# A recommendation tower on one core: the order of Gram and layer steps rewritten, and the dense part of the first layer read from its own tile

## The chip, the cores and the metric

The kernel runs on one core of one Trainium2 chip. The metric is device time in microseconds (us) for one execution; lower is better. A core has five engines with instruction streams of their own: TensorE (PE in the rows; its weight loads are PEld), VectorE (DVE), ScalarE (ACT), GpSimd (POOL) and SyncE (SP, which here only issues transfers). They meet through semaphores. SBUF is the on-chip memory, PSUM the eight banks into which TensorE writes.

## The reference, cut to what matters

```python
e = jnp.stack([tbl_0[ids[:, 0]], ..., tbl_25[ids[:, 25]]], axis=1)      # (512, 26, 128)
combined = jnp.concatenate([dense[:, None, :], e], axis=1)              # (512, 27, 128)
interactions = jnp.einsum('bfd,bgd->bfg', combined, combined)           # one Gram matrix a row
z = jnp.concatenate([dense, interactions[:, iu, ju]], axis=1)           # upper triangle, 351 pairs
h = jnp.concatenate([z, dense], axis=1)                                 # 607 columns
h = jnp.maximum(h @ W_top1 + b_top1, 0.0)                               # 607 -> 512
h = jnp.maximum(h @ W_top2 + b_top2, 0.0)                               # 512 -> 256
y = h @ W_top3                                                          # 256 -> 1
```

All values are fp32. There are 512 rows of the batch. Nine of the 26 tables have 1,000 rows, the other seventeen 1,250 to 125,000.

## The kernel before, in words

The batch is cut into four tiles of 128 rows. For each tile the kernel needs the 27 feature vectors of a row as columns, 128 values deep: `emb_t[128, tile, row, slot]`, with 32 slots (27 used) for each row.

**Getting the features.** The nine small tables are loaded whole by SP, and their rows are picked by a product with a one-hot matrix, for all 512 rows at once ("hot" steps, `h` in the table of the order). ACT and DVE build the one-hot matrices, PE multiplies (lines 533 and 536), ACT copies the result into `emb_t` (line 376). The rows of the seventeen other tables are gathered by 68 indirect transfers that POOL issues (line 335); PE transposes them group by group, five groups a tile (line 549, `g0` to `g4`; `g0` begins with the dense features), into one of two PSUM banks that alternate, and ACT or DVE copies the bank into `emb_t` (lines 394 and 395, or 470 and 471). For tiles 1 to 3 ACT copies groups 0, 2 and 4, DVE groups 1 and 3; for tile 0 DVE copies groups 0 and 2.

**Gram.** PE makes the Gram matrices of a tile in two halves of 64 rows (`u0`, `u1`; line 565). ACT and DVE copy each half into `z`, eight copies each (lines 403 and 479). `z` has two buffers for four tiles.

**Layers.** Layer one has four output blocks of 128 columns. A block is the dense part (`x_part`, line 516, weights `w_x`, moving operand the dense features of the tile) and the pair part (`l0` to `l3`, line 594), accumulated in PSUM, then ReLU on ACT into `h1_t` (line 410). For tiles 0 and 1 eight small transfers on SP's queue (lines 311 and 313) fold `z` so that a block takes four products instead of seven. `x` steps hold the dense parts of blocks 0 and 1; those of blocks 2 and 3 go with `l2` and `l3` and wait until the ReLU has read block 0 or 1, since all blocks of a tile share banks 6 and 7. Layer two (`e`, line 605) needs all four blocks, ACT and DVE finish one half of it each (lines 418 and 488); layer three (`y`, lines 613 and 615) leaves a value a row, which ACT copies out (line 422).

**What sets the order.** Each engine runs its stream strictly in the order of a hand-written table of words, `ORDER` (line 29): PE, ACT and DVE each walk through the same list of steps and issue their own part. A step that waits on an engine holds everything behind it on that engine. Groups of tile t+1 are spread between the layer steps of tile t, and layer one of tile t stands behind the Gram of the same tile:

```python
    "u0-1 y1 g0 x2 l0:2 g1 l1:2 g2 l2:2 g3 l3:2 e2 g4 y2",
    "u0-1 x3 l0-3:3 e3 y3",
```

Of the kernel before, what the change touches and what calls it, by code (L numbers as in the profile page):

```python
# [9 lines left out]
ACT = mybir.ActivationFunctionType  # L10

P = 128
# [9 lines left out]
def features(group):  # L22
# [4 lines left out]


ORDER = [
    "h h g0 h g1 h g2 h g3 h g4 h h h",  # L30
    "u0 g0 u1 g1 g2 g3 g4",
    "u0-1 g0 x0 l0:0 l1:0 g1 l2:0 l3:0 g2 e0 g3 y0 x1 l0:1 l1:1 g4 l2:1 l3:1 e1",
    "u0-1 y1 g0 x2 l0:2 g1 l1:2 g2 l2:2 g3 l3:2 e2 g4 y2",
    "u0-1 x3 l0-3:3 e3 y3",
]


def plan_steps():
    steps, hots = [], 0
    for t, line in enumerate(ORDER, -1):  # L40
        for word in line.split():
            kind, what = word[0], word[1:]
            what, _, tile = what.partition(":")
            first, _, last = what.partition("-")
            for n in range(int(first or 0), int(last or first or 0) + 1):
                if kind == "h":
                    steps.append(("hot", 0, hots))
                    hots += 1
                else:
                    steps.append({"g": ("group", t + 1, n), "u": ("gram", t, n), "l": ("l1", int(tile or 0), n),  # L50
                                  "e": ("end", n), "y": ("y", n), "x": ("x", n)}[kind])
    return steps


def dlrm_tower(nc, dense, ids, tables, w1, b1, w2, b2, w3, out):
# [3 lines left out]
    T = B // P  # L59
# [26 lines left out]
    steps = plan_steps()  # L86
# [3 lines left out]
    def bank_of(s):  # L90
        return banked.index(s) % 2
# [16 lines left out]
    def depth(k):  # L108

        return ONES_AT + 1 if k == NQ - 1 else P  # L110
# [24 lines left out]
    with ExitStack() as ctx:  # L135
        def sb(name, shape, dt=F32):
            return ctx.enter_context(nc.sbuf_tensor(name, shape, dt))
# [7 lines left out]
        x_rows = sb("x_rows", [P, T, D])  # L145
        rows = sb("rows", [P, T, len(gathered), D])
        emb_t = sb("emb_t", [P, T, P, SLOTS])
        z = sb("z", [P, 2, NQ, P])
        w_pair = sb("w_pair", [P, NQ, N1])
        w_fold = sb("w_fold", [P, KF, N1])  # L150
        w_x = sb("w_x", [P, N1])
# [12 lines left out]
        hot = sb("hot", [P, OHB, B], F32R)  # L164
        away = sb("away", [P, 2, B])
        h1_t = sb("h1_t", [P, 2, NB, P])
        w_xb = h1_t[:, 1].rearrange("p c b -> p (c b)")
        h2_t = sb("h2_t", [P, N2 // P, P])
        y = sb("y", [1, P, T])
# [3 lines left out]
        ROT, GRAM, H = 0, 2, 6  # L173
# [71 lines left out]

        Y_PS = ps[:, H, BK - P:BK]

        def block_ps(c):
            return ps[:, H + c % 2, c // 2 * P:(c // 2 + 1) * P]

        def group_copies(s):
            _, t, g = s
            m = 0
            for f0, n in GROUPS[g]:
                yield (emb_t[:, t, :, f0:f0 + n],
                       ps[:, ROT + bank_of(s), m * P:(m + n) * P].rearrange("p (f b) -> p b f", f=n))
                m += n

        block = ctx.enter_context(nc.Block())
# [80 lines left out]
        @block.scalar  # L340
        def _(act):
            act.dma_start(x_rows[:], dense.rearrange("(p t) d -> p t d", p=P)).then_inc(x_in, 16)

            act.wait_ge(zeros_ready, 1)
            nc.scalar.copy(w_pair[:].rearrange("p k n -> p (k n)"),
                           zeros[:].to_broadcast([P, NQ * N1])).then_inc(w_pair_zeroed, 1)

            def split_hi(n):
                act.wait_ge(tab_in[n], 32)
                if n >= SPLIT:  # L350
                    act.wait_ge(hot_used, (n - SPLIT + 1) * R8)
                nc.scalar.copy(tab_hi[0:RP, n % SPLIT], tab[0:RP, n % RAW]).then_inc(hi_ready, 1)

            def build_hots(n):
                act.wait_ge(ids_bc_act, n + 1)
                if n == 0:
                    act.wait_ge(row_no_ready, 1)
                for m, c in enumerate(ACT_CHUNKS):
                    a = n * len(ACT_CHUNKS) + m
                    if a >= 2:  # L360
                        act.wait_ge(hot_act, a - 1)
                    nc.scalar.activation(away[0:RP, a % 2], ps[0:RP, IDA + n % 2, :], ACT.Abs,  # L362
                                         bias=neg_row[0:RP, c:c + 1]).then_inc(away_ready, 1)
                for m, c in enumerate(ACT_CHUNKS):
                    a = n * len(ACT_CHUNKS) + m
                    k = n * R8 + c
                    act.wait_ge(away_ready, a + 1)
                    if k >= OHB:
                        act.wait_ge(hot_used, k - OHB + 1)
                    nc.scalar.activation(hot[0:RP, k % OHB], away[0:RP, a % 2], ACT.Relu, bias=1.0,  # L370
                                         scale=-1.0).then_inc(hot_act, 1)

            def store_hot(s):
                _, _, n = s
                act.wait_ge(hot_used, (n + 1) * R8)
                nc.scalar.copy(emb_t[:, :, :, ONEHOT[n]],  # L376
                               ps[:, ROT + bank_of(s), :].rearrange("p (t b) -> p t b", t=T)).then_inc(stored_act, 1)

            split_hi(0)
            build_hots(0)  # L380
            split_hi(1)
            for s in steps:
                if s[0] == "hot":
                    n = s[2]
                    if n + 1 < NH:
                        build_hots(n + 1)
                    store_hot(s)
                    if n + 2 < NH:
                        split_hi(n + 2)
                elif s[0] == "group" and stored_by_act(s):  # L390
                    act.wait_ge(group_ps, s[1] * NG + s[2] + 1)
                    copies = list(group_copies(s))
                    for dst, src in copies[:-1]:
                        nc.scalar.copy(dst, src)
                    nc.scalar.copy(*copies[-1]).then_inc(stored_act, 1)  # L395
                elif s[0] == "gram":
                    _, t, u = s
                    act.wait_ge(gram_ps, t * NU + u + 1)
                    if u == 0 and t >= 2:
                        wait_z_free(act, t)  # L400
                    for q, src, dst in z_copies(t, u):
                        if act_stores(q):
                            last = nc.scalar.copy(dst, src)  # L403
                    last.then_inc(z_act, 1)
                elif s[0] == "l1":
                    _, t, c = s
                    if c == 0 and t >= 2:
                        act.wait_ge(l2_ps, 2 * (t - 1))
                    act.wait_ge(l1_ps, t * NB + c + 1)
                    nc.scalar.activation(h1_t[:, t % 2, c], block_ps(c), ACT.Relu).then_inc(h1_ready, 1)  # L410
                elif s[0] == "end":
                    t = s[1]
                    if t == 0:
                        act.wait_ge(small_in, 32)
                    act.wait_ge(l2_ps, 2 * t + 1)
                    if t >= 1:
                        act.wait_ge(y_ps, t)
                    nc.scalar.activation(h2_t[:, 0], h2_ps(0), ACT.Relu, bias=b_2[:, 0:1]).then_inc(h2_act, 1)
                elif s[0] == "y":
                    t = s[1]  # L420
                    act.wait_ge(y_ps, t + 1)
                    nc.scalar.copy(y[:, :, t], Y_PS[0:1]).then_inc(y_ready, 1)
# [68 lines left out]
        def _(pe):  # L491
# [21 lines left out]
            def x_part(t, c):  # L513
                if t * NB + c >= 2:
                    pe.wait_ge(h1_ready, t * NB + c - 1)
                nc.tensor.matmul(block_ps(c), w_x[:, c * P:(c + 1) * P], emb_t[:, t, :, 0], start=True, stop=False)  # L516

            pe.wait_ge(ids_t_ready, 1)
            broadcast_ids(0)
# [1 line left out]
            for s in steps:  # L521
# [47 lines left out]
                elif s[0] == "x":  # L569
# [6 lines left out]
                        pe.wait_ge(w_fold_in, 16 * (NCOL - 4 * KF + 2))  # L576
                    if t == ND:
                        pe.wait_ge(w_pair_in, 16 * (NCOL + 1))
                    if t >= 1:
                        pe.wait_ge(y_ready, t)  # L580
                    x_part(t, 1)
                    x_part(t, 0)
                elif s[0] == "l1":
# [7 lines left out]
                        wait_z(pe, (t + 1) * NU)  # L591
                    weights, nk = (w_fold, KF) if t < ND else (w_pair, NQ)
                    for k in range(nk):
                        last = nc.tensor.matmul(block_ps(c), weights[0:depth(k), k, cols], z[0:depth(k), t % 2, k, :],  # L594
                                                start=False, stop=k == nk - 1)
                    last.then_inc(l1_ps, 1)
                elif s[0] == "end":
                    t = s[1]
                    if t == 0:
                        pe.wait_ge(w_2_in, 16)  # L600
                    for m in range(N2 // P):
                        for c in range(NB):
                            if m == 0:
                                pe.wait_ge(h1_ready, t * NB + max(c + 1, NB - 1))
                            last = nc.tensor.matmul(h2_ps(m), w_2[:, c, m * P:(m + 1) * P], h1_t[:, t % 2, c],  # L605
                                                    start=c == 0, stop=c == NB - 1)
                        last.then_inc(l2_ps, 1)
# [29 lines left out]
```

## Time and profile before

| | |
|---|---|
| median of three runs | 208.81 us (205.89 to 209.12) |
| the profiled execution: time, span of its instructions | 208.81 us, 207.0 us |
| PE busy | 121.4 us, 59% |
| PEld busy | 101.9 us, 49% |
| DVE busy | 80.6 us, 39% |
| ACT busy | 79.0 us, 38% |
| POOL busy | 66.3 us, 32% |
| mean granted clock of TensorE | 0.794 of full speed |
| shares of the chain that ended last | PE 48%, unknown 21%, issue 16%, ACT 6%, DVE 6% |

The profiled execution is the median run itself. The busy shares are means over two stages that differ. Up to about 126 us the features are collected, and PE waits for long stretches; from 126.83 us on, Grams and layers run, and PE is the engine that has the most to do. The time after the last instruction and around the span is 208.81 - 207.0 = 1.8 us.

### The profile page before, as it was taken

The numbers are of one execution on the slowest core, as the hardware profiler recorded it, in microseconds if no ns is written. First come the engines' busy times: TensorE is split into PE (matmuls) and PEld (weight loads), VectorE is DVE, ScalarE is ACT, GpSimd is POOL, SyncE is SP. The second block draws the span as 40 slices with busy tenths as digits, with TensorE's granted clock in tenths as the row PEclk, the third lists the DMA queues.
The fourth block names the chain that finished last, engine by engine and source line by source line (L and its number), as shares of the span: only waits on it lengthen the run. The fifth ranks groups of instructions, "written<-read, shape, count | busy, mean of one in ns | idle before, by whom it ended". The sixth has DMA issues, their size and how long they took to land.

```text
span 207.0 us, 2681 instructions
## 1 busy us (share of the span) xinstructions
PE 121.4 (59%) x1038; PEld 101.9 (49%) x1038; DVE 80.6 (39%) x152; ACT 79.0 (38%) x157; POOL 66.3 (32%) x75
## 2 busy tenths in 40 slices
PE   1799007700029020000499997669999939995895
PEld 0376005400026010000366786559989939984894
DVE  3798146211004001011679993926520371109000
ACT  7855115101030030100749872936632390239111
POOL 3777747777778677771000000000000000000000
PEclk9999855875557955555579999966999996999589
DMA  6487622622112711110075000000000000000000
GB/s 191 119 251 205 173 65 55 175 56 51 52 51 72 229 42 51 51 51 25 0 232 181 13 0 3 0 7 7 2 8 3 0 3 0 0 5 0 3 0 0
DMA packets 6304, 12.58 MB, mean 61 GB/s; under 512 B 2545, under 2 KB 3157, under 8 KB 6163
## 3 DMA queue, kind: packets, MB, share of 16 engines
q1 hardware_dynamic: 3971, 7.68, 12.5%
q0 software_dynamic: 2176, 4.46, 7.9%
q10 hardware_dynamic: 144, 0.26, 0.5%
q8 instruction: 8, 0.13, 0.3%
q14 instruction: 5, 0.04, 0.1%
HBM read 11.27 MB, written 0.00 MB: 54 GB/s over the span
## 4 chain that ended last, share of the span: by engine, by line
PE 48%; another core or an unknown queue 21%; issue 16%; ACT 6%; DVE 6%; DMA 2%; ACTq 0%
PE ps L594 11%; PE ps L533 9%; PE ps L536 8%; PE ps L565 7%; DVE z L479 5%; PE ps L605 3%; PE ps L516 3%; PE ps L549 3%; DMA ids_i<-in_ids_dram 2%; ACT emb_t L376 2%; PE ps L503 1%; ACT z L403 1%; ACT hot L370 1%; PE ps L506 1%
## 5 line engine op out<-in xcount | busy, mean ns | idle before, releaser
L335 POOL DMA_INDIRECT rows<-in_tbl_dram,ids_i x68 | 65.5, 963 | 27.0 <-issue 23.6
L533 PE MATMUL ps<-hot,tab_hi 125*128 125x512 f32 x72 | 34.3, 476 | 56.1 <-issue 32.1
L452 DVE TENSOR_SCALAR hot<-ps,row_no 125x512 fp32r<-125x512 f32 x54 | 37.6, 745 | 66.5 <-remote 49.0
L533 PEld LDWEIGHTS ps<-hot,tab_hi 125*128 125x128 f32 x72 | 16.8, 234 | 62.5 <-issue 34.0
L536 PE MATMUL ps<-hot,tab_lo 125*128 125x512 f32 x72 | 32.9, 457 | 0.7 <-issue 0.7
L370 ACT ACTIVATE hot<-away 125x512 fp32r<-125x512 f32 x18 | 10.9, 627 | 46.7 <-remote 24.4
L479 DVE COPY z<-ps 32x112 f32<-32x112 f32 (+1 forms) x64 | 21.8, 341 | 13.1 <-PE ps L565 12.2
L403 ACT COPY z<-ps 32x112 f32<-32x112 f32 (+1 forms) x64 | 21.9, 342 | 11.8 <-PE ps L565 11.0
L565 PE MATMUL ps<-emb_t 128*64 128x52 f32 x512 | 18.6, 240 | 2.7 <-ACT emb_t L376 1.2
L565 PEld LDWEIGHTS ps<-emb_t 128*64 128x64 f32 x512 | 18.0, 157 | 3.7 <-ACT emb_t L395 1.8
L594 PE MATMUL ps<-z,w_pair 128*128 128x128 f32 (+1 forms) x112 | 17.9, 328 | 2.9 <-DVE z L479 2.9
L594 PEld LDWEIGHTS ps<-z,w_pair 128*128 128x128 f32 (+1 forms) x112 | 17.7, 244 | 3.4 <-ACT z L403 3.3
L536 PEld LDWEIGHTS ps<-hot,tab_lo 125*128 125x128 f32 x72 | 16.5, 229 | 4.8 <-issue 1.2
L549 PE MATMUL ps<-ident,rows 128*128 128x128 f32 x68 | 11.5, 286 | 12.0 <-issue 9.2
L376 ACT COPY emb_t<-ps 128x512 f32<-128x512 f32 x9 | 9.5, 1057 | 19.3 <-issue 12.6
L549 PEld LDWEIGHTS ps<-ident,rows 128*128 128x128 f32 x68 | 8.0, 146 | 14.1 <-issue 14.1
L410 ACT ACTIVATE h_t<-ps 128x128 f32<-128x128 f32 x16 | 4.3, 278 | 25.4 <-PE ps L594 25.4
L395 ACT COPY emb_t<-ps 128x512 f32<-128x512 f32 (+2 forms) x12 | 7.6, 629 | 16.0 <-remote 14.2
L488 DVE TENSOR_SCALAR h_t<-ps,b 128x128 f32<-128x128 f32 x4 | 1.4, 351 | 27.5 <-PE ps L605 27.5
L516 PE MATMUL ps<-emb_t,w_x 128*128 128x128 f32 x32 | 9.3, 400 | 3.8 <-issue 3.2
L362 ACT ACTIVATE away<-ps,neg_row 125x512 f32<-125x512 f32 x18 | 11.3, 681 | 0.4 <-PE ps L506 0.4
L441 DVE TENSOR_TENSOR tab_lo<-tab,tab_hi 125x1024 fp32r<-125x1024 f32 x9 | 11.0, 1217 | 0.1
(42 smaller groups left out, 88.2 us busy)
## 6 DMA issues: line engine op xcount, KB each, us to landing
tab<-in_tbl_dram SPq DMA_DIRECT2D x9, 448.0 KB
rows<-in_tbl_dram,ids_i POOLq DMA_INDIRECT x68
w_fold<-w_pair SPq DMA_DIRECT2D x1, 1024.0 KB
w<-in_W_top_dram SPq DMA_DIRECT2D x1, 512.0 KB
tab<-in_tbl_dram SPq DMA_DIRECT2D x9, 52.0 KB
x_rows<-in_r_dense_features_dram ACTq DMA_DIRECT2D x1, 256.0 KB, 3.1
w_x<-in_W_top_dram SPq DMA_DIRECT2D x1, 256.0 KB
h_t<-in_W_top_dram SPq DMA_DIRECT2D x1, 256.0 KB
```

Source lines behind the costliest of these rows:

```text
L335: pool.indirect_dma_start(out=rows[:, t, gathered.index(f), :], out_offset=None, in_=tables[f - 1], in_offset=bass.IndirectOffsetOnAxis(id ...
L370: nc.scalar.activation(hot[0:RP, k % OHB], away[0:RP, a % 2], ACT.Relu, bias=1.0, scale=-1.0).then_inc(hot_act, 1)
L376: nc.scalar.copy(emb_t[:, :, :, ONEHOT[n]], ps[:, ROT + bank_of(s), :].rearrange("p (t b) -> p t b", t=T)).then_inc(stored_act, 1)
L403: last = nc.scalar.copy(dst, src)
L452: nc.vector.tensor_scalar(hot[0:RP, k % OHB], ps[0:RP, IDV + n % 2, :], row_no[0:RP, c:c + 1], None, ALU.is_equal).then_inc(hot_dve, 1)
L479: last = nc.vector.tensor_copy(dst, src)
L516: nc.tensor.matmul(block_ps(c), w_x[:, c * P:(c + 1) * P], emb_t[:, t, :, 0], start=True, stop=False)
L533: nc.tensor.matmul(bank, tab_hi[0:RP, n % SPLIT, c], one_hot, start=c == 0, stop=False)
L536: nc.tensor.matmul(bank, tab_lo[0:RP, n % SPLIT, c], one_hot, start=False, stop=c == R8 - 1).then_inc(hot_used, 1)
L549: last = nc.tensor.transpose(ps[:, ROT + bank_of(s), m * P:(m + 1) * P], src, ident[:])
L565: last = nc.tensor.matmul(ps[32 * q:32 * (q + GT), bank, col:col + GC], emb_t[:, t, b0:b0 + GT, :].rearrange("p b f -> p (b f)"), emb_t[:, ...
L594: last = nc.tensor.matmul(block_ps(c), weights[0:depth(k), k, cols], z[0:depth(k), t % 2, k, :], start=False, stop=k == nk - 1)
```

## The change

The table of the order now names the tile with every step, and the steps of different tiles are interleaved in another way: the Gram of tile 1 follows that of tile 0 before any layer; then the layers of tile 0 come, then the Gram of tile 2, the layers of tile 1, and so on. The layers of a tile thus stand one Gram later. The last gap, behind the Gram of tile 3, holds layer two of tile 2. The layers of tile 3 write to banks 0 and 1 (which no group needs any more) instead of 6 and 7, so that they need not wait until layer three of tile 2 is read.

Separately, the dense features of a tile are copied a second time, as 128 contiguous columns, into a new tile `x_t`, by the engine that copies group 0 (DVE for tile 0, ACT for the others), ahead of its copy into `emb_t`; `x_part` reads `x_t` instead of slot 0 of `emb_t`, where a value lies at every 32nd place.

```diff
 ORDER = [
...
-    "u0-1 y1 g0 x2 l0:2 g1 l1:2 g2 l2:2 g3 l3:2 e2 g4 y2",
-    "u0-1 x3 l0-3:3 e3 y3",
...
+    "x1 l0-3:1 e1 g0:3 y1 x2 l0-1:2 g1:3 l2-3:2 g2-4:3",
+    "u0-1:3 x3 e2 l0-1:3 y2 l2-3:3 e3 y3",
 ]
...
+        x_t = sb("x_t", [P, T, P])
...
-        def block_ps(c):
-            return ps[:, H + c % 2, c // 2 * P:(c // 2 + 1) * P]
+        def block_ps(t, c):
+
+            return ps[:, (ROT if t == T - 1 else H) + c % 2, c // 2 * P:(c // 2 + 1) * P]
...
-                yield (emb_t[:, t, :, f0:f0 + n],
-                       ps[:, ROT + bank_of(s), m * P:(m + n) * P].rearrange("p (f b) -> p b f", f=n))
+                src = ps[:, ROT + bank_of(s), m * P:(m + n) * P]
+                if f0 == 0:
+                    yield x_t[:, t], src[:, 0:P]
+                yield emb_t[:, t, :, f0:f0 + n], src.rearrange("p (f b) -> p b f", f=n)
...
-                nc.tensor.matmul(block_ps(c), w_x[:, c * P:(c + 1) * P], emb_t[:, t, :, 0], start=True, stop=False)
+                nc.tensor.matmul(block_ps(t, c), w_x[:, c * P:(c + 1) * P], x_t[:, t], start=True, stop=False)
...
-                    if t >= 1:
+                    if 1 <= t < T - 1:
                         pe.wait_ge(y_ready, t)
                     x_part(t, 1)
                     x_part(t, 0)
...
                     if t == 0:
                         pe.wait_ge(w_2_in, 16)
+                    elif t == T - 1:
+                        pe.wait_ge(y_ready, t)
                     for m in range(N2 // P):
```

How the table moves instructions is read from the order of the built programs. The lines of the changed kernel are five to seven higher: its 521 is 516 of before (dense part), 554 is 549 (transposes), 570 is 565 (Gram), 599 is 594 (pair part), 612 is 605 (layer two), 620 and 622 are 613 and 615 (layer three); on ACT 408 is 403 (copies into `z`), 415 is 410 (ReLU of layer one), 423 is 418, 427 is 422. In these rows `h_t` is `h1_t` or `h2_t`, `w` is `w_2` or `w_3`.

PE before, around the Gram of tile 2 (from layer two of tile 1 to the dense part of tile 2):

```order
L605 MATMUL ps<-h_t,w 128x128 [waits h1_ready] x4
L605 MATMUL ps<-h_t,w 128x128 x4
L565 MATMUL ps<-emb_t 64x52 [waits stored_act,stored_dve,z_act,z_dve]
L565 MATMUL ps<-emb_t 64x52 x31
L565 MATMUL ps<-emb_t 64x52 [waits z_dve,z_act]
L565 MATMUL ps<-emb_t 64x52 x31
L613 MATMUL ps<-h_t,w 128x128 [waits h2_act]
L615 MATMUL ps<-h_t,w 128x128 [waits h2_dve]
L549 MATMUL ps<-ident,x_rows 128x128 [waits stored_dve,rows_in3_0,x_in]
L549 MATMUL ps<-ident,rows 128x128 x3
L516 MATMUL ps<-emb_t,w_x 128x128 [waits h1_ready,y_ready,w_pair_in]
L516 MATMUL ps<-emb_t,w_x 128x128 [waits h1_ready]
```

PE now, around the same Gram (from group 4 of tile 2 to the pair part of tile 1):

```order
L554 MATMUL ps<-ident,rows 128x128 [waits stored_act,rows_in2_4]
L554 MATMUL ps<-ident,rows 128x128
L620 MATMUL ps<-h_t,w 128x128 [waits h2_act,small_in]
L622 MATMUL ps<-h_t,w 128x128 [waits h2_dve]
L570 MATMUL ps<-emb_t 64x52 [waits stored_act,stored_dve,z_act,z_dve]
L570 MATMUL ps<-emb_t 64x52 x31
L570 MATMUL ps<-emb_t 64x52 [waits z_dve,z_act]
L570 MATMUL ps<-emb_t 64x52 x31
L521 MATMUL ps<-x_t,w_x 128x128 [waits h1_ready,y_ready]
L521 MATMUL ps<-x_t,w_x 128x128 [waits h1_ready]
L599 MATMUL ps<-z,w_fold 128x128 [waits folded1]
L599 MATMUL ps<-z,w_fold 128x128 x7
```

Behind the Gram, where short steps stood and then layer one of the same tile, layer one of the tile before now stands; ahead of it stand groups 2 to 4 in a row and layer three of tile 0.

ACT before, from the second half of the Gram of tile 2 on:

```order
L403 COPY z<-ps 32x16x7 [waits gram_ps]
L403 COPY z<-ps 32x16x7
L403 COPY z<-ps 32x16x6 x2
L403 COPY z<-ps 32x16x7 x2
L403 COPY z<-ps 32x16x6 x2
L422 COPY y<-ps 1x128 [waits y_ps]
L395 COPY emb_t<-ps 128x128x4 [waits group_ps]
L410 ACTIVATE h_t<-ps 128x128 [waits l1_ps,l2_ps]
```

ACT now, from the same place on:

```order
L408 COPY z<-ps 32x16x7 [waits gram_ps]
L408 COPY z<-ps 32x16x7
L408 COPY z<-ps 32x16x6 x2
L408 COPY z<-ps 32x16x7 x2
L408 COPY z<-ps 32x16x6 x2
L415 ACTIVATE h_t<-ps 128x128 [waits l1_ps] x4
L423 ACTIVATE h_t<-ps,b 128x128 [waits y_ps,l2_ps]
L399 COPY x_t<-ps 128x128 [waits group_ps]
L400 COPY emb_t<-ps 128x128x4
L427 COPY y<-ps 1x128 [waits y_ps]
```

The ReLU of tile 1's blocks now stands directly behind the copies of tile 2's Gram; PE needs the first of them for its third block.

PE before, from the Gram of tile 3 on:

```order
L565 MATMUL ps<-emb_t 64x52 [waits z_dve,z_act]
L565 MATMUL ps<-emb_t 64x52 x31
L516 MATMUL ps<-emb_t,w_x 128x128 [waits h1_ready,y_ready]
L516 MATMUL ps<-emb_t,w_x 128x128 [waits h1_ready]
L594 MATMUL ps<-z,w_pair 128x128 [waits z_dve,z_act]
L594 MATMUL ps<-z,w_pair 128x128 x13
```

PE now, from the same Gram on:

```order
L570 MATMUL ps<-emb_t 64x52 [waits z_dve,z_act]
L570 MATMUL ps<-emb_t 64x52 x31
L521 MATMUL ps<-x_t,w_x 128x128 [waits h1_ready] x2
L612 MATMUL ps<-h_t,w 128x128 [waits h1_ready] x4
L612 MATMUL ps<-h_t,w 128x128 x4
L599 MATMUL ps<-z,w_pair 128x128 [waits z_dve,z_act]
L599 MATMUL ps<-z,w_pair 128x128 x13
```

Sixteen instructions of layer two of tile 2 (each of these rows' matmuls is two instructions in the trace) now stand between the Gram of tile 3 and the step that waits for its copies.

## Rows read from the trace of the kernel before

**Rows 1.** PE over time: start us, length us, what, [idle before it <-releaser].

```profile
126.83 2.08 PE L565 MATMUL ps<-emb_t 128*64 128x52 f32 x64 [1.19 <-ACT emb_t L376]
...
135.44 1.03 PE L549 MATMUL ps<-ident,rows 128*128 128x128 f32 x6 [2.26 <-DVE emb_t L471]
137.55 6.54 PE L565 MATMUL ps<-emb_t 128*64 128x52 f32 x128 [1.09 <-ACT emb_t L395]
144.03 0.33 PE L549 MATMUL ps<-ident,x_rows 128*128 128x128 f32 x1
...
154.48 1.12 PE L516 MATMUL ps<-emb_t,w_x 128*128 128x128 f32 x4 [0.46 <-ACT y L422]
...
170.25 1.10 PE L516 MATMUL ps<-emb_t,w_x 128*128 128x128 f32 x4 [3.24 <-issue]
...
184.22 3.94 PE L565 MATMUL ps<-emb_t 128*64 128x52 f32 x128 [0.38 <-issue]
...
192.13 6.13 PE L594 MATMUL ps<-z,w_pair 128*128 128x128 f32 x28 [2.91 <-DVE z L479]
...
204.49 0.49 PE L615 MATMUL ps<-h_t,w 128*128 128x128 f32 x2 [0.22 <-DVE h_t L488]
```

**Rows 2.** The chain that ended last: start us, us of the chain, what.

```profile
151.23 1.79 PE ps L605 x16
...
159.38 0.89 PE ps L594 x8
...
162.06 3.87 PE ps L565 x128
...
171.35 2.91 PE ps L594 x14
...
176.26 0.44 PE ps L549 x4
176.70 0.43 PE ps L516 x2
177.13 1.56 PE ps L594 x14
```

**Rows 3.** Stretches: busy us (instructions) of PE, PEld, DVE, ACT, POOL; clock; DMA.

```profile
136.00:137.00 1.00, 0.47 (x3) 0.20 (x2) 0.80 (x2) 0.50 (x1) 0.00 (x0) 0.75 0.02 5
...
171.00:174.00 3.00, 3.00 (x16) 3.00 (x16) 0.00 (x0) 0.00 (x0) 0.00 (x0) 0.50 0.00 0
...
189.00:190.00 1.00, 0.21 (x1) 0.00 (x0) 0.94 (x4) 0.95 (x4) 0.00 (x0) 1.00 0.00 0
...
191.00:192.00 1.00, 0.00 (x0) 0.00 (x0) 0.95 (x3) 0.95 (x3) 0.00 (x0) 0.55 0.00 0
```

**Rows 4.** ACT over time.

```profile
109.20 0.38 ACT L394 COPY emb_t<-ps 128x128 f32<-128x128 f32 x1
109.36 0.68 ACT L395 COPY emb_t<-ps 128x384 f32<-128x384 f32 x1
...
147.06 0.59 ACT L395 COPY emb_t<-ps 128x512 f32<-128x512 f32 x1
...
149.50 0.28 ACT L410 ACTIVATE h_t<-ps 128x128 f32<-128x128 f32 x1 [1.50 <-PE ps L594]
...
164.11 5.65 ACT L403 COPY z<-ps 32x112 f32<-32x112 f32 x16 [2.54 <-PE ps L565]
```

**Rows 5.** SP's queue over time: the last fold transfer of tile 1.

```profile
152.68 0.55 SPq L313 DMA_DIRECT2D z<-z  x1
```

**Rows 6.** DVE over time, while POOL gathers.

```profile
32.85 0.69 DVE L471 COPY emb_t<-ps 128x512 f32<-128x512 f32 x1 [2.15 <-remote]
...
81.25 0.75 DVE L452 TENSOR_SCALAR hot<-ps,row_no 125x512 fp32r<-125x512 f32 x1 [15.67 <-remote]
```

**Rows 7.** PE over time: first product of two tables, one after the other.

```profile
113.57 0.50 PE L533 MATMUL ps<-hot,tab_hi 125*128 125x512 f32 x1
...
118.08 0.50 PE L533 MATMUL ps<-hot,tab_hi 125*128 125x512 f32 x1
```

More of the change, by code:

```diff
@@ L29 @@
 ORDER = [
-    "h h g0 h g1 h g2 h g3 h g4 h h h",
-    "u0 g0 u1 g1 g2 g3 g4",
-    "u0-1 g0 x0 l0:0 l1:0 g1 l2:0 l3:0 g2 e0 g3 y0 x1 l0:1 l1:1 g4 l2:1 l3:1 e1",
-    "u0-1 y1 g0 x2 l0:2 g1 l1:2 g2 l2:2 g3 l3:2 e2 g4 y2",
-    "u0-1 x3 l0-3:3 e3 y3",
[5 rows of a table added]
 ]
 def plan_steps():
+    kinds = {"h": "hot", "g": "group", "u": "gram", "l": "l1", "e": "end", "y": "y", "x": "x"}
     steps, hots = [], 0
-    for t, line in enumerate(ORDER, -1):
-        for word in line.split():
-            kind, what = word[0], word[1:]
+    for word in " ".join(ORDER).split():
+        kind, what = word[0], word[1:]
+        if kind == "h":
+            steps.append(("hot", 0, hots))
+            hots += 1
+        elif kind in "xey":
+            steps.append((kinds[kind], int(what)))
+        else:
             what, _, tile = what.partition(":")
             first, _, last = what.partition("-")
[L45 to L51, printed above, removed]
+            for n in range(int(first), int(last or first) + 1):
+                steps.append((kinds[kind], int(tile), n))
     return steps
@@ L409, in _ @@
                     act.wait_ge(l1_ps, t * NB + c + 1)
-                    nc.scalar.activation(h1_t[:, t % 2, c], block_ps(c), ACT.Relu).then_inc(h1_ready, 1)
+                    nc.scalar.activation(h1_t[:, t % 2, c], block_ps(t, c), ACT.Relu).then_inc(h1_ready, 1)
                 elif s[0] == "end":
@@ L593, in _ @@
                     for k in range(nk):
-                        last = nc.tensor.matmul(block_ps(c), weights[0:depth(k), k, cols], z[0:depth(k), t % 2, k, :],
+                        last = nc.tensor.matmul(block_ps(t, c), weights[0:depth(k), k, cols], z[0:depth(k), t % 2, k, :],
                                                 start=False, stop=k == nk - 1)
```

3 rows, old and new, of the table ORDER are left out of this document.

## The prediction, made before the changed kernel ran

> **What bounds the kernel now.** Read first the stretches of the page: up to 126 us the features are collected (the first Gram starts at 126.83 [rows 1]), and there the change adds one copy of DVE and moves nothing. So the forecast is made for the part behind it, and there from the Gram of tile 1 on, since up to that Gram both orders run the same steps. Next the timeline of PE, to see how long it is without work and who ends the wait. Then the chain of waits, because its pieces are the time from one step to the next, while a duration in the timeline runs on into the next step. Last the granted clock.
>
> From the end of tile 1's Gram, 144.03, to the end of the last product, 204.49 + 0.49, PE has 60.95 us [rows 1]. I split them into work, half clock and waits.
>
> Work at full clock, by pieces of the chain [rows 2]: nine sets of four transposes (tiles 2 and 3 have 36) at 0.44 make 3.96; two pairs of Gram halves at 3.87 make 7.74; eight folded blocks at 0.89 and eight unfolded at 1.56 make 19.6; layer two four times 1.79, 7.16; layer three's 16 instructions at the 0.11 that a folded product takes (0.89 / 8), 1.76. Sum 40.2. The 16 dense parts cost 0.43 each [rows 2], 6.9; a product of the same size in the pair part takes 2 x 0.11 = 0.22.
>
> Half clock: the first 14 products after the drain of tile 2 took 2.91, against 1.56 for 14 at full clock [rows 2], a loss of 1.35; the 28 after the drain of tile 3 took 6.13 [rows 1] against 3.12, a loss of 3.0. The granted clock shows why: 0.50, the lower of the two levels, from 171 to 174, and 0.55 in the mean of 191 to 192, when PE had been idle since a little after 189 [rows 3].
>
> Waits that the timeline shows: 3.24 and 2.91, PE waiting for ACT and DVE to copy a whole Gram into `z` before layer one of the same tile; and 0.46, 0.38 and 0.22 [rows 1]. Sum 7.2. Together 40.2 + 6.9 + 4.35 + 7.2 = 58.7; the missing 2.3 are small gaps, and ends that the timeline puts past the next issue.
>
> **What the change does to each term.**
>
> *The drains.* Layer one of tile t now stands behind the Gram of tile t+1, so `z` of tile t is long complete. The 3.24 goes, and with it the fall of the clock behind it. The fold transfers are issued as before; tile 1's are out at 152.68 + 0.55 [rows 5], and the block that reads them will not be reached before 158.
>
> *The dense parts.* Unknown price: between 0.22, the nearest product with a contiguous moving operand, and 0.43, no gain. I take 0.22, since matrix size and weights are alike and only the stride differs. 16 x 0.21 = 3.4 us less work; from 40.2 + 6.9 to 40.2 + 3.5 = 43.7.
>
> *The copies into `x_t`.* On ACT a 128-column copy holds back the next one by 0.16 (109.20 to 109.36) and lasts 0.38 [rows 4]; between these ends I take 0.16. The one ahead of tile 1's Gram delays it by 0.1, the others count in the waits below. DVE's copy for tile 0 goes where its group copy stood at 32.85 [rows 6], with PE waiting anyway: nothing. (If that cover fails, see the fourth rival.)
>
> *What is late next.* ACT, in strict order, has the ReLU of layer one queued behind the copies of a Gram. I walk through the new order; from PE's last issue to an engine's start are 0.17 (162.06 + 3.87 / 2 = 163.99 to ACT's 164.11, about), a Gram's copies take 5.65, a group's copy 0.59, a ReLU 0.28 [rows 4].
> - Third block of tile 0: PE has the second Gram half (about 3.0 at half clock), two dense parts, two blocks and four transposes, 5.7 in all; ACT needs 0.17 + 5.65 + 0.28 of ReLU. Wait about 0.6.
> - Group 4 of tile 2 needs the bank of group 2: 0.17 + 0.59 of copy less 0.44 of group 3, wait 0.4. Before, layer steps lay between groups.
> - Gram of tile 2 needs group 4's copy. Before tile 1's Gram this cost 1.09 past the modelled end of the transposes [rows 1], some 1.2; layer three (0.44) covers part. Wait 0.65.
> - Third block of tile 1: PE has 1.94 + 0.45 + 1.79 = 4.2 to do from the end of tile 2's first half, ACT 0.17 + 5.65 + 0.28 to the end of the first ReLU. **Wait 2.0, on PE, and new.**
> - Dense part of tile 2 needs the output of tile 1, on ACT now behind group 0's two copies. With ACT free the same wait was 0.46 [rows 1]; I take 0.7.
> - Group 4 of tile 3, 0.4; Gram of tile 3, with nothing between, 1.2.
> - Layer one of tile 3 needs its own `z`: ACT 0.17 + 5.65, PE has 1.94 + 0.45 + 1.79 of layer two. Wait 1.7, in place of 2.91.
> - Last layer three, as now: 0.4.
>
> Sum with the 0.1: 8.1. Of the 2.3 us of small gaps I leave half, 1.1. So 43.7 + 8.1 + 1.1 = 52.9 against 60.95: **8.0 us less, if the clock stays up.**
>
> *The clock.* It fell after 3.24 us without work, and at 191 after little more than 2 [rows 1, 3]; it did not fall over the 0.46 at 154 or the 0.38 at 184 (the Gram behind the latter took 3.94, full speed). The new waits of 2.0 and 1.7 lie between, nearer to the 2. I count one fall at 1.35: 6.7 us less. From the profiled execution's 208.81 us (span 207.0 and 1.8 around it), which is also the median of the three runs, **202.1 us**. The runs themselves differ by 3.2 us, and a measurement of this kernel tells about 2% from no change.
>
> **Rivals.**
> 1. *No fall of the clock.* 208.81 - 8.0 = 200.8 us. For it: the waits are shorter than any that was followed by a fall. Against it: only little.
> 2. *The stretches of groups let the clock fall too.* Groups 2 to 4 now stand in a row ahead of the Grams of tiles 2 and 3, with waits of 0.4 and 0.65 to 1.2 between. Before the Gram of tile 1, the same pattern (transposes, 2.26 of idle, transposes, 1.09 of idle) brought the clock down in the 136th us, and that Gram took 6.54 instead of about 3.9 [rows 1, 3]. Two more falls at 1.35 to 2.6 each: about 206 us. Against it: the idle times there sum to 3.4, here to 1.1 and 1.6. The Trainium skill, page "TensorE: Matmul & The Clock Gate", Part 4, says that for transposes the full clock does not engage, as they do not count as busy work in the same way. By that rule these stretches would be as good as idle, and this rival would decide; the trace has transposes only together with long waits ahead of a fall, so it does not tell the two apart.
> 3. *The contiguous copy does nothing*, because it was not the stride. Dense parts stay at 0.43; 14 of the 16 lie on PE's path (two stand ahead of the drain of tile 3): 14 x 0.21 = 2.9, 205.0 us. For it: only that no row shows a dense part from contiguous columns.
> 4. *Slower: the added copy of DVE among the gathers.* While POOL gathers, single instructions of DVE stand for up to 15.67 us with a wait that nothing visible holds [rows 6]. `x_t` for tile 0 is an instruction more in that time. If DVE falls behind by a table there, this table is worked off after the gathers, on PE's path: 118.08 - 113.57 = 4.5 us each [rows 7]. One table: 206.6. It decides from two on: 211.1 us, slower than before; three, 215.6. Against it: the wait itself only moves from the group's copy to the new one, and a copy that waits for nothing follows its predecessor at once.
>
> **How the numbers follow.** Forecast, one fall of the clock: 0.40, with its own range of 200.5 to 204 (a second fall at 1.35 above). No fall: 0.22. Falls at the groups: 0.15. No gain from `x_t`: 0.13. A table or more lost among the gathers: 0.07, half of it for two and more; the rest is open. For 8 in 10, the range goes from 198.5 (no fall, and most of the 2.9 us by which the fastest run was under the median) to 206.3 (rivals 2 and one lost table). Faster by over 2% means below 204.6: the forecast, no fall, and a part of rivals 2 and 3, 0.68. Within 2%: 0.28. Slower by over 2%, from 213.0: 0.04.
>
> **What would show it.** In the changed profile: dense parts at 0.22 a piece in the chain; layer one of tile 2 no longer behind a wait of 3 us; a wait of about 2 before the third block of tile 1, ended by ACT, and one of 1.7 before layer one of tile 3; the clock at 0.50 once behind one of these. It would be wrong if the first Gram began much later or earlier than 126.8, for then the gathers decide, or if the clock were at 0.50 during the Grams of tiles 2 and 3.

## The result, and the profile after

Measured: 202.59 us median of 12 executions (201.65 to 204.87), against 208.8 of before (205.57 to 209.61, 12 executions). The ratio is 0.979, 95% interval 0.972 to 0.986: faster beyond the noise, but since the interval holds 0.98, whether by more than 2% is not decided. The ratio compares only executions within 1.5% of the fastest of the same kernel, which of before are four of the twelve and do not include the median run that [rows 1] show. The profiled execution took 203.52 us with a span of 201.7; the granted clock is 0.797 in the mean, as good as before's 0.794, because most of the time at half clock lies among the gathers.

PE of the changed kernel over time, from the first Gram on: the rows with an idle time ahead of them, as in [rows 1].

```profile
128.55 2.08 PE L570 MATMUL ps<-emb_t 128*64 128x52 f32 x64 [1.20 <-ACT emb_t L381]
...
139.72 5.99 PE L570 MATMUL ps<-emb_t 128*64 128x52 f32 x128 [1.09 <-ACT emb_t L400]
145.64 0.71 PE L521 MATMUL ps<-x_t,w_x 128*128 128x128 f32 x4
...
149.48 0.49 PE L521 MATMUL ps<-x_t,w_x 128*128 128x128 f32 x2 [0.90 <-ACT h_t L415]
...
155.53 0.41 PE L554 MATMUL ps<-ident,rows 128*128 128x128 f32 x2 [0.46 <-ACT emb_t L400]
...
157.02 3.94 PE L570 MATMUL ps<-emb_t 128*64 128x52 f32 x128 [0.64 <-ACT emb_t L400]
...
165.14 0.49 PE L521 MATMUL ps<-x_t,w_x 128*128 128x128 f32 x2 [1.75 <-ACT h_t L415]
...
171.01 0.68 PE L521 MATMUL ps<-x_t,w_x 128*128 128x128 f32 x4 [0.65 <-issue]
...
180.16 0.41 PE L554 MATMUL ps<-ident,rows 128*128 128x128 f32 x2 [0.46 <-ACT emb_t L400]
181.66 3.94 PE L570 MATMUL ps<-emb_t 128*64 128x52 f32 x128 [1.09 <-ACT emb_t L400]
...
189.63 3.36 PE L599 MATMUL ps<-z,w_pair 128*128 128x128 f32 x28 [1.61 <-DVE z L484]
...
199.25 0.49 PE L622 MATMUL ps<-h_t,w 128*128 128x128 f32 x2 [0.22 <-DVE h_t L493]
```

Read three things. Behind the Gram of tile 1, which ends at 145.64, the two long waits of before, 3.24 and 2.91, are gone as such; nine waits stand there in place of five, none over 1.75, and their sum is 7.78 us against 7.21 before. So **PE does not idle less**. Next, the 28 products behind the last drain (the time in which a Gram's results are copied out of PSUM while PE waits) take 3.36 where they took 6.13 [rows 1]: full clock. And from the first Gram to the end of the last product it is 199.25 + 0.49 - 128.55 = 71.19 us, against 204.49 + 0.49 - 126.83 = 78.15: 6.96 less, of which the profiled spans show 5.3, because the first Gram begins 1.72 later.

The chain of waits, dense part and pair part (as in [rows 2]); and the stretches of the Gram of tile 2 and of the two longest waits (as in [rows 3]):

```profile
175.25 0.22 PE ps L521 x2
175.48 1.56 PE ps L599 x14
```

```profile
157.00:161.00 4.00, 3.98 (x129) 3.94 (x130) 1.80 (x6) 1.81 (x6) 0.00 (x0) 1.00 0.02 4
163.00:165.00 2.00, 0.39 (x4) 0.20 (x2) 1.72 (x6) 1.92 (x8) 0.00 (x0) 1.00 0.00 0
188.00:189.00 1.00, 0.03 (x1) 0.00 (x0) 0.96 (x4) 0.96 (x4) 0.00 (x0) 1.00 0.00 0
```

A dense part takes 0.22 instead of 0.43, and the clock is at 1.00 (2.4 GHz) through the waits.

Put together, from the end of tile 1's Gram on, the stage went from 60.95 to 54.10 us (145.64 to 199.74): 6.85 less. The half clock that is gone is 2.91 - 1.56 = 1.35 and, timeline against timeline, 6.13 - 3.36 = 2.77, so 4.12; 16 x 0.21 = 3.4 of strided reading is gone too; listed waits are 0.6 more. That makes 6.9 of the 6.85. The small gaps that remain, some 2.5 us, did not change.

### The profile page after: what moved, and what is told of

Its sections match the earlier page's. It is cut to its first block, busy times and chain, and to the rows that moved or that the text cites. A ratio compares the mean times of both kernels' runs of the same rounds, so it can differ in the third digit from the quotient of the medians.

```text
span 201.7 us, 2685 instructions
## 1 busy us (share of the span) xinstructions
PE 114.9 (57%) x1038; PEld 95.1 (47%) x1038; DVE 80.8 (40%) x153; ACT 79.2 (39%) x160; POOL 65.6 (33%) x75
## 4 chain that ended last, share of the span: by engine, by line
PE 36%; another core or an unknown queue 27%; issue 14%; ACT 14%; DVE 6%; DMA 2%; ACTq 0%
PE ps L599 8%; PE ps L538 7%; PE ps L541 7%; ACT z L408 5%; DVE z L484 5%; PE ps L570 5%; PE ps L612 3%; PE ps L554 3%; ACT emb_t L400 2%; DMA ids_i<-in_ids_dram 2%; ACT emb_t L381 2%; ACT away L367 2%; ACT tab_hi L357 2%; PE ps L521 1%
## 5 line engine op out<-in xcount | busy, mean ns | idle before, releaser
L340 POOL DMA_INDIRECT rows<-in_tbl_dram,ids_i x68 | 64.8, 953 | 25.1 <-issue 22.2
L570 PE MATMUL ps<-emb_t 128*64 128x52 f32 x512 | 18.0, 236 | 4.0 <-ACT emb_t L400 2.8
L570 PEld LDWEIGHTS ps<-emb_t 128*64 128x64 f32 x512 | 17.5, 153 | 5.3 <-ACT emb_t L400 3.6
L554 PE MATMUL ps<-ident,rows 128*128 128x128 f32 x68 | 12.1, 303 | 11.6 <-ACT emb_t L400 7.5
L599 PE MATMUL ps<-z,w_pair 128*128 128x128 f32 (+1 forms) x112 | 13.6, 275 | 1.6 <-DVE z L484 1.6
L599 PEld LDWEIGHTS ps<-z,w_pair 128*128 128x128 f32 (+1 forms) x112 | 13.0, 192 | 1.8 <-ACT z L408 1.8
L357 ACT CAST tab_hi<-tab 125x1024 fp32r<-125x1024 f32 x9 | 9.5, 1055 | 0.3 <-DMA tab<-in_tbl_dram 0.3
L476 DVE COPY emb_t<-ps 128x512 f32<-128x512 f32 (+1 forms) x8 | 5.2, 650 | 8.8 <-PE ps L554 8.8
```

The lines of the kernel that those rows point to most:

```text
L340: pool.indirect_dma_start(out=rows[:, t, gathered.index(f), :], out_offset=None, in_=tables[f - 1], in_offset=bass.IndirectOffsetOnAxis(id ...
L554: last = nc.tensor.transpose(ps[:, ROT + bank_of(s), m * P:(m + 1) * P], src, ident[:])
L570: last = nc.tensor.matmul(ps[32 * q:32 * (q + GT), bank, col:col + GC], emb_t[:, t, b0:b0 + GT, :].rearrange("p b f -> p (b f)"), emb_t[:, ...
L599: last = nc.tensor.matmul(block_ps(t, c), weights[0:depth(k), k, cols], z[0:depth(k), t % 2, k, :], start=False, stop=k == nk - 1)
```

## The experiments

The unit in which they are compared is, beside the time, the stage from the end of tile 1's Gram to the end of the last product in each profile. Up to there all ten profiles run the same steps on PE, and yet they differ: the start of the first Gram wanders (below), and the Gram of tile 1 takes 5.18 to 6.64 us, because the clock comes up at different points of it. The changed kernel itself had 5.99 and 6.56 in its two profiles, so this is not the work of an edit.

**The order alone.** `x_t` is taken out again; the order and the banks of tile 3 stay as in the changed kernel:

```diff
-                if f0 == 0:
-                    yield x_t[:, t], src[:, 0:P]
...
-w_x[:, c * P:(c + 1) * P], x_t[:, t]
+w_x[:, c * P:(c + 1) * P], emb_t[:, t, :, 0]
```

> The new order and the new banks alone; the dense part is read from slot 0 of emb_t as before, and x_t is not made. Theory (drains hidden, contiguous columns a separate gain): dense parts at 0.43 again, but some of them lie ahead of waits that take them in (two ahead of the third block of tile 0, two ahead of that of tile 1, two ahead of layer one of tile 3), so 10 of 16 cost 0.21: 2.1 us over the changed kernel, near 204.7 us. Rival (the order alone brings everything, the copies cost ACT what they save PE): no difference, near 202.6 us.

Measured: 203.98 us (203.56 to 204.39). PE over time:

```profile
127.83 2.08 PE L567 MATMUL ps<-emb_t 128*64 128x52 f32 x64 [1.19 <-ACT emb_t L378]
...
138.67 5.19 PE L567 MATMUL ps<-emb_t 128*64 128x52 f32 x128 [1.09 <-ACT emb_t L397]
...
164.30 0.69 PE L518 MATMUL ps<-emb_t,w_x 128*128 128x128 f32 x2 [1.39 <-ACT h_t L412]
...
190.06 3.36 PE L596 MATMUL ps<-z,w_pair 128*128 128x128 f32 x28 [1.36 <-DVE z L481]
...
200.11 0.49 PE L619 MATMUL ps<-h_t,w 128*128 128x128 f32 x2 [0.22 <-DVE h_t L490]
```

The stage is 56.82 us (143.78 to 200.60): 4.13 under before, 2.72 over the changed kernel (2.1 expected). Counted from the first Gram it would be 5.38 under before, but the rest of that is the Gram of tile 1, which both orders run alike: 5.19 here, with a granted clock of 0.76 from 139 to 144, against 6.54 before, with 0.50 from 138 to 143. The waits shrink where a slower dense part stands ahead of them, 1.39 for 1.75 and 1.36 for 1.61, as the theory says. The order's 4.13 is as much as the half clock, 4.12; the waits sum to 7.15 us against 7.21 before, so the drains, hidden as meant, gave their idle time back to other waits. Without its waits the stage is 53.74 us before, 49.67 here and 46.32 in the changed kernel; the second step, 3.35, is the 16 dense parts at 0.21.

**The copy alone**, in the old order:

```diff
+        x_t = sb("x_t", [P, T, P])
...
+                if f0 == 0:
+                    yield x_t[:, t], src[:, 0:P]
...
-w_x[:, c * P:(c + 1) * P], emb_t[:, t, :, 0]
+w_x[:, c * P:(c + 1) * P], x_t[:, t]
```

> The order of before, with x_t made and read. Theory: the two drains and the half clock behind them stay (first block of tile 2 still at 2.9 in the chain for 14 products), 14 of 16 dense parts save 0.21: 2.9 us less than before, near 205.9 us. Rival (the dense part's gain is taken by the copies on ACT, or by longer drains): near 208.8 us.

Measured: 205.34 us (205.02 to 208.04). First and last row of PE and the blocks behind the two drains, then the chain, then the stretches of the first drain and of the blocks behind the second:

```profile
126.70 2.08 PE L568 MATMUL ps<-emb_t 128*64 128x52 f32 x64 [1.20 <-ACT emb_t L379]
...
169.07 0.68 PE L519 MATMUL ps<-x_t,w_x 128*128 128x128 f32 x4 [3.20 <-issue]
...
188.88 6.02 PE L597 MATMUL ps<-z,w_pair 128*128 128x128 f32 x28 [3.44 <-ACT z L406]
...
200.70 0.49 PE L618 MATMUL ps<-h_t,w 128*128 128x128 f32 x2 [0.22 <-DVE h_t L491]
```

```profile
169.75 1.56 PE ps L597 x14
```

```profile
165.00:169.00 4.00, 0.87 (x8) 0.63 (x7) 3.40 (x11) 3.85 (x14) 0.00 (x0) 1.00 0.00 0
...
189.00:194.00 5.00, 5.00 (x24) 5.00 (x25) 0.00 (x0) 0.28 (x1) 0.00 (x0) 0.50 0.01 3
```

The time came near the expected 205.9, but not as expected: the 14 products behind the first drain took 1.56 here, not 2.9. PE had been idle for 3.20, as long as before, and the clock stayed. Behind the second drain, 3.44 of idle, it fell to 0.50 as before. So the stage, 57.16 us (144.03 to 201.19), is 3.79 under before's, of which 1.35 is this fall that did not happen and 2.4 the dense parts (2.9 expected). Sixteen of them save 3.4, and waits take some of it back: the drain ahead of tile 3's layer one is longer by 0.5, which is what two faster dense parts ahead of it give and what the expectation counted; and a wait of 0.64 for ACT's ReLU is new ahead of the third block of tile 0, where two more dense parts lie ahead of a wait, which it did not count. Whether a pause of some 3 us lets the clock fall differs between one execution and another.

**The copy for tile 0 out of the gathers.** In the changed kernel DVE makes it from `emb_t` behind the last table:

```diff
-                if f0 == 0:
+                if f0 == 0 and t > 0:
...
+                        nc.vector.tensor_copy(x_t[:, 0], emb_t[:, 0, :, 0])
                         dve.wait_ge(w_x_in, 32)
```

> The changed kernel, but x_t of tile 0 is copied by DVE from emb_t behind the last table, so that no instruction is added among the gathers. If the added instruction is why the first Gram begins at 128.55 instead of 126.83: first Gram near 126.8 and 1.7 us less, near 200.9 us. If the start of the first Gram wanders by itself from run to run: near 202.6 us, no difference.

Measured: 201.99 us (201.57 to 203.0), within the spread of the changed kernel. The first Gram of this kernel:

```profile
128.00 2.08 PE L571 MATMUL ps<-emb_t 128*64 128x52 f32 x64 [1.20 <-ACT emb_t L381]
```

It is at 128.00 without the added instruction, and was at 126.70 with it in the run before and at 127.83 without it in the one before that. The start wanders by itself; the added copy is not the cause of the 1.72.

**The drains filled.** The kernel before, with products that nobody reads in both drains:

```diff
+            def fill(n, bank):
+                for _ in range(n):
+                    nc.tensor.matmul(ps[:, bank, BK - P:BK], w_x[:, 0:P], w_2[:, 0, 0:P], start=True, stop=True)
...
+                        fill(13, H + 1)
...
+                        if t == T - 1:
+                            fill(13, ROT)
                         wait_z(pe, (t + 1) * NU)
```

> The kernel before, with 13 products whose results nobody reads put into each of the two drains (ahead of the dense part of tile 2, and ahead of layer one of tile 3), so that PE works through them. Theory (the half clock is half of what the drains cost): waits stay, the granted clock stays at full, 14 products behind the first drain take 1.56 instead of 2.91 and 28 behind the second 3.1 instead of 6.1: 4.35 us less, near 204.5 us. Rival (the clock falls for another reason, or the fillers only lengthen the drain): no gain or a loss, 208.8 us or more.

Measured: 205.47 us (205.28 to 205.86). PE over time, the chain at the second drain (the line 515 is the filling), the stretches of the first drain and of the blocks behind the second:

```profile
127.47 2.08 PE L569 MATMUL ps<-emb_t 128*64 128x52 f32 x64 [1.20 <-ACT emb_t L376]
...
170.89 1.13 PE L520 MATMUL ps<-emb_t,w_x 128*128 128x128 f32 x4 [0.32 <-ACT y L422]
...
201.19 0.49 PE L622 MATMUL ps<-h_t,w 128*128 128x128 f32 x2 [0.22 <-DVE h_t L488]
```

```profile
188.64 2.90 PE ps L515 x26
191.60 3.36 PE ps L601 x28
```

```profile
166.00:171.00 5.00, 4.68 (x55) 4.43 (x52) 4.26 (x13) 4.82 (x15) 0.00 (x0) 1.00 0.02 3
...
191.60:194.90 3.30, 3.30 (x29) 3.30 (x30) 0.00 (x0) 0.28 (x1) 0.00 (x0) 1.00 0.00 0
```

The stage is 56.92 us (144.76 to 201.68), 4.03 under before (4.35 expected; 4.12 by the half clock as measured above), with every drain as long as it was and 26 products of work added. This is the clearest of the runs: keeping PE's clock up through two waits that stay is worth 4.03 us, more than half of what the whole change brings to the stage. The rival falls.

The row at 170.89 also names what ends the first drain: the dense part of tile 2 waits until ACT has copied out the output of tile 1 (`y`), and this copy stands behind the 16 copies of the Gram on ACT's queue. The prediction put this wait down to the copies into `z` themselves. The kernel before does the same: ACT's copies into `z` end at 169.76 [rows 4], its copy of `y` runs from 169.78 to 170.15, and PE goes on at 170.25.

**The changed kernel again.**

> The changed kernel once more, as the reference for the other runs on this chip. Near 202.6 us. If its first Gram begins at another time than 128.55, the start wanders by itself; the clock may or may not fall behind the wait of 1.75 ahead of the third block of tile 1.

Measured: 202.65 us (201.95 to 203.28).

```profile
127.58 2.08 PE L570 MATMUL ps<-emb_t 128*64 128x52 f32 x64 [1.19 <-ACT emb_t L381]
...
163.99 0.49 PE L521 MATMUL ps<-x_t,w_x 128*128 128x128 f32 x2 [1.72 <-ACT h_t L415]
...
188.44 3.36 PE L599 MATMUL ps<-z,w_pair 128*128 128x128 f32 x28 [1.57 <-DVE z L484]
...
198.06 0.49 PE L622 MATMUL ps<-h_t,w 128*128 128x128 f32 x2 [0.22 <-DVE h_t L493]
```

The stage is 53.46 us (145.09 to 198.55), against 54.10 in the first profile, with 7.13 of waits against 7.78; the clock holds again, and the first Gram lies 1 us earlier. The difference in the waits is nearly all ahead of the third block of tile 0, 0.32 against 0.90, where PE comes later when the Gram of tile 1 has run longer at half clock (6.56 against 5.99).

**ReLU between the halves.** What makes the new wait of 1.75? The first two blocks of tile 1 are put between the halves of tile 2's Gram:

```diff
-    "x0 l0-1:0 g0:2 l2-3:0 g1:2 e0 g2-4:2 y0 u0-1:2",
-    "x1 l0-3:1 e1 g0:3 y1 x2 l0-1:2 g1:3 l2-3:2 g2-4:3",
+    "x0 l0-1:0 g0:2 l2-3:0 g1:2 e0 g2-4:2 y0 u0:2",
+    "x1 l0-1:1 u1:2 l2-3:1 e1 g0:3 y1 x2 l0-1:2 g1:3 l2-3:2 g2-4:3",
```

> The changed kernel, but the dense parts and first two blocks of tile 1 stand between the two halves of tile 2's Gram, so that ACT meets their ReLU ahead of the copies of the second half. Theory (the wait of 1.75 ahead of the third block is ACT's strict order, ReLU behind 16 copies): this wait goes, and a wait of about 1.1 comes ahead of layer two of tile 1, whose third ReLU now stands behind the copies of the second half; 0.8 us less, near 201.8 us. Rival (the wait is the block's own data or PE's bank): it stays at 1.75, 202.6 us.

Measured: 201.93 us (199.46 to 204.03); by the time alone this can't be told from the changed kernel. PE over time shows the mechanism:

```profile
125.06 2.08 PE L570 MATMUL ps<-emb_t 128*64 128x52 f32 x64 [1.20 <-ACT emb_t L381]
...
159.88 0.49 PE L521 MATMUL ps<-x_t,w_x 128*128 128x128 f32 x2
...
163.15 2.05 PE L612 MATMUL ps<-h_t,w 128*128 128x128 f32 x16 [0.78 <-ACT h_t L415]
...
195.18 0.49 PE L622 MATMUL ps<-h_t,w 128*128 128x128 f32 x2 [0.22 <-DVE h_t L493]
```

The third block (159.88) has no wait, and layer two has one of 0.78, for a ReLU that now stands behind the second half's copies. The wait is ACT's strict order and moves with it. The 0.8 us that were expected of it do not show: the stage is 53.53 us (142.14 to 195.67), between 53.46 and 54.10 of the changed kernel's two profiles.

**Gram of tile 3 ahead of the layers of tile 2.**

```diff
-    "x1 l0-3:1 e1 g0:3 y1 x2 l0-1:2 g1:3 l2-3:2 g2-4:3",
-    "u0-1:3 x3 e2 l0-1:3 y2 l2-3:3 e3 y3",
+    "x1 l0-3:1 e1 g0:3 y1 g1-4:3 u0-1:3",
+    "x2 l0-3:2 e2 x3 y2 l0-3:3 e3 y3",
```

> The changed kernel, but the Gram of tile 3 goes ahead of the layers of tile 2, as for the other tiles, so that layer one of tile 3 has all layers of tile 2 between itself and its Gram. Theory: the wait of 1.61 ahead of layer one of tile 3 goes, and the 0.65 ahead of tile 2's dense part; a wait of about 0.7 comes ahead of the third block of tile 2 (unfolded blocks are longer, 1.56, and cover more of ACT's copies): 1.6 us less, near 201.0 us. Rival (ACT, with the ReLUs behind the copies, becomes the bound and gives the gain back): 202.6 us or more.

Measured: 201.01 us (200.32 to 201.36).

```profile
127.21 2.08 PE L570 MATMUL ps<-emb_t 128*64 128x52 f32 x64 [1.20 <-ACT emb_t L381]
...
180.56 0.49 PE L521 MATMUL ps<-x_t,w_x 128*128 128x128 f32 x2 [0.41 <-ACT h_t L415]
...
186.95 3.29 PE L599 MATMUL ps<-z,w_pair 128*128 128x128 f32 x28
...
196.04 0.49 PE L622 MATMUL ps<-h_t,w 128*128 128x128 f32 x2 [0.22 <-DVE h_t L493]
```

The stage is 51.75 us (144.78 to 196.53), 2.35 and 1.71 under the two profiles of the changed kernel (1.6 expected). The drain of tile 3 is now covered by all layers of tile 2 (186.95, no wait), and the third block of tile 2 waits 0.41, since an unfolded block covers more of ACT's copies.

**The groups spread again**, over the run before:

```diff
-    "x0 l0-1:0 g0:2 l2-3:0 g1:2 e0 g2-4:2 y0 u0-1:2",
-    "x1 l0-3:1 e1 g0:3 y1 x2 l0-1:2 g1:3 l2-3:2 g2-4:3",
-    "u0-1:3 x3 e2 l0-1:3 y2 l2-3:3 e3 y3",
+    "x0 l0:0 g0:2 l1:0 g1:2 l2:0 g2:2 l3:0 g3-4:2 e0 u0:2 y0 u1:2",
+    "x1 l0:1 g0:3 l1:1 g1:3 l2:1 g2:3 l3:1 g3-4:3 e1 u0:3 y1 u1:3",
+    "x2 l0-3:2 x3 e2 l0:3 y2 l1-3:3 e3 y3",
```

(The lines with a minus are the changed kernel's.)

> As the run before, and the groups of the next tile are spread between the blocks again, two of them into the place of the wait ahead of the third block; layer three goes between the halves of a Gram. Theory: the waits of 0.46 (twice), 0.64 and 1.09 around the groups go, since layer two covers the last copy; the wait of 1.75 shrinks by the groups' 0.88; a wait of about 1.1 comes ahead of the dense parts of tiles 1 and 2, for the output behind the first half's copies. In all 5 us less than the changed kernel, near 197.5 us. Rival (DVE and ACT get in each other's way, groups' copies delay the ReLU): 200 us or more.

Measured: **196.96 us** (195.79 to 197.39), the lowest median of all; 5.7 under the changed kernel on the same chip.

```profile
127.94 2.08 PE L570 MATMUL ps<-emb_t 128*64 128x52 f32 x64 [1.20 <-ACT emb_t L381]
...
138.85 5.18 PE L570 MATMUL ps<-emb_t 128*64 128x52 f32 x128 [1.09 <-ACT emb_t L400]
...
148.23 0.49 PE L521 MATMUL ps<-x_t,w_x 128*128 128x128 f32 x2 [0.90 <-ACT h_t L415]
...
159.00 0.71 PE L521 MATMUL ps<-x_t,w_x 128*128 128x128 f32 x4 [0.74 <-ACT y L427]
...
173.00 0.68 PE L521 MATMUL ps<-x_t,w_x 128*128 128x128 f32 x4 [0.87 <-issue]
...
180.75 0.71 PE L521 MATMUL ps<-x_t,w_x 128*128 128x128 f32 x4 [0.37 <-ACT h_t L415]
...
192.63 0.49 PE L622 MATMUL ps<-h_t,w 128*128 128x128 f32 x2 [0.22 <-DVE h_t L493]
```

Five waits are left, 3.1 us together, and the stage is 49.16 us (143.96 to 193.12), 4.94 and 4.30 under the changed kernel's two profiles (5 expected). Another 1.1 to 1.5 us of the profiled execution lie ahead of the stage, mostly in a Gram of tile 1 that took 5.18 here against 5.99 and 6.56; whether the other executions had this too is not shown. The wait ahead of the third block of tile 1 is gone altogether: two groups of transposes and the wait for layer three's output stand in its place. Here, at last, the idle time itself fell.

## Why the number came out right, and which steps did not

The time, 202.59 against 202.1, lies in the range. That the two are so close is in part luck, as two terms missed in opposite directions. The steps behind it:

- **The dense parts: right.** 0.22 a piece, from the nearest row with a contiguous operand. Rival 3 is out.
- **The new waits: right in place and order, the releaser with one exception.** The rows name none for the 0.65, and the 1.61 was ended by DVE's half of the copies and not by ACT's. The forecasts 0.6, 0.4, 0.65, 2.0, 0.7, 0.4, 1.2, 1.7, 0.4 stand against 0.90, 0.46, 0.64, 1.75, 0.65, 0.46, 1.09, 1.61, 0.22. The largest, ACT's ReLU behind a Gram's copies, was shown by moving it. The first, 0.90, was 0.32 in the second profile.
- **The small gaps: mis-sized.** Of before's 2.3 us half was to stay, 1.1, and no row was given for the half. From the end of tile 1's Gram the changed kernel needs 54.10 us; less 43.7 of work and 7.78 of waits, 2.6 remain. They were not 2.3 before either: the prediction took the 6.13 from the timeline and the 3.12 from the chain, and so counted 3.0 of half clock where timeline against timeline gives 2.77. With that, 2.5 remained before and 2.6 in the order alone. So nothing of this term went, and the stage saved 6.85 with the clock up, not 8.0.
- **The clock: wrong.** One fall at 1.35 was counted; none came behind the Gram of tile 1 in any of the seven profiles with the new order, over waits of 1.76 and less. On this step rival 1 held, though not its 200.8 us, which left out the same small gaps. In my sum the fall (1.35 too much) and the small gaps (1.5 too little) have nearly the same size and opposite signs, so the total fits though both terms missed. The margin is smaller than I read it: before's last product ahead of the second drain ends at 189.21, and the mean of 0.55 from 191 to 192 [rows 3] puts the fall near 191.1, so 1.9 us later and not a little over 2.
- **Rival 2** did not happen: the Grams of tiles 2 and 3 took 3.94 each, at 1.00, behind a stretch of transposes and waits of 0.46 and 0.64 to 1.09. The Trainium skill, page "TensorE: Matmul & The Clock Gate", Part 4, says of transposes that the full clock does not engage for them; in this order, where they stand between products, the granted clock stays at 1.00 across them and the trace shows no cost of it.
- **Rival 4** did not happen either: the first Gram lies between 125.06 and 128.55 in all ten profiles, with and without the added copy.

What the sum did not say, though it held the numbers, is where the gain of the order comes from. Idle time on PE went from 7.21 to 7.78 (7.13 in the second profile). The order pays because it cuts two pauses of 3 us into pieces over which the clock stays up: the order alone took 4.13 off the stage with 7.15 of idle time, and the filled drains, with the old order and the old drains, took off 4.03.

## What to carry to other kernels

Count the half-clock stretch behind a long pause of TensorE as part of what the pause costs; here it was 4.1 us behind 6.2 us of pauses, and dummy products got nearly all of it back without touching the schedule. When a drain is hidden behind the next tile's work, look at what stands behind that work's copies on the copying engine: a strict queue turns the drain into a wait one step later, and something (here, the next tile's transposes) has to be placed there. A small operand that is read over and over is worth a contiguous copy if the copying engine has 0.16 us to spare.

## What the runs showed that was not expected

- A pause of 3.20 us let the clock fall in one profile and not in another: before's first drain (3.24) was followed by 2.91 for 14 products, that of the copy alone (3.20) by 1.56. Behind the second drain (2.91 and 3.44) it fell both times.
- The kernel before, executed 26 times in all, took 186.81, 194.15 and 200.96 us in one execution each, next to a median of 208.6 to 208.9 in each group. No profile caught one of these, and only one execution of this kernel was profiled at all, so whether a fall of the clock is missing in them is not known. The first two are too short for the tail to explain, whose waits and half clock sum to some 11 us; the time among the gathers, where engines stand for up to 15.67 us with nothing visible to wait for [rows 6], seems to be the stretch with that much to give, which is not shown. What holds DVE and ACT there stays open; nothing here was tried on it.
